# Moving the scaling of a quantised feed-forward input from VectorE to ScalarE, and its small factors to GpSimd

## The chip, the cores and the metric

The kernel runs on one core of one Trainium2 chip. The metric is the device time of one execution in microseconds (us). A core has five engines that run their own instruction streams in program order and meet only at semaphores: TensorE (PE in the profile; its weight loads are PEld), VectorE (DVE), ScalarE (ACT), GpSimd (POOL) and SyncE (SP).

## The reference

Eight sequences of 128 tokens with 128 features go through two layers of gated cross attention and feed-forward. The change touches the first feed-forward, whose weights and activations are quantised:

```python
x = x + tanh(g_xattn[0]) * L0_xattn(layernorm(x), ctx, ctx, ...)
x = x + tanh(g_ffn[0])   * L0_ffn(layernorm(x), w_gate, w_up, w_down)
x = x + tanh(g_xattn[1]) * L1_xattn(layernorm(x), ctx, ctx, ...)
x = x + tanh(g_ffn[1])   * L1_ffn(layernorm(x), ...)          # 16 experts, top 2, and a shared one

def _act_quant(x):                       # one scale for each token
    scale = 127.0 / clip(max(abs(x), axis=-1), 1e-05)
    return clip(round(x * scale), -128.0, 127.0) / scale
def _bitlinear(x, w):
    return einsum('bsi,oi->bso', _act_quant(x), _weight_quant(w))
# L0_ffn(x) = bitlinear(silu(bitlinear(x, w_gate)) * bitlinear(x, w_up), w_down)
```

## The kernel before, in words

Each engine's program is written out by hand, and that order is the schedule. Sequences are numbered 0 to 7 and go through the input side of the feed-forward in two halves, s = 0 (sequences 0 to 3) and s = 1 (4 to 7), 128 tokens of a sequence on the 128 partitions.

For a half, `x_quantize(s)` on VectorE takes the normalised input `f_xn`, finds the largest magnitude of each token (L798), turns it into the dequantisation factor and its reciprocal (L801, L804), makes two small factors `f_deq` for the gate and the up projection (L805, L806), multiplies the half by the reciprocal into `f_t` (L808), and rounds it into bfloat16 `f_xq` by adding and taking away a large constant, MAGIC (L811). TensorE transposes `f_xq` into PSUM (`xq_transposes`, L1312), ScalarE copies that to `f_xqT` (`xqT_copy`, L541), and `gate_up(n)` on TensorE multiplies by the quantised weights (L1326).

For each sequence n, ScalarE applies silu (L547), VectorE's `ffn(n)` makes the product h (L860), its largest magnitude (L863), the factor (L866), the reciprocal (L869) and the output factor `f_ah[:, n, 3:4]` (L873). ScalarE scales h with MAGIC added (`hidden_scale`, L555), TensorE transposes it in float32 (`h_transposes`, L1335), ScalarE takes MAGIC away (`hT_copy`, L561), TensorE projects down (`down`, L1348), and VectorE's `ffn_residual(n)` (L847) adds the result, times the output factor, into x.

Around the first half, the attention of sequence 7 ends: ScalarE's last exponential (L479), TensorE's last `heads` (L1238), and on ScalarE a load of the silu table (L536) just ahead of `xqT_copy(0)`. On TensorE `xq_transposes(0)` is followed by `keys_times_queries(0)` (L1120), a product for the second layer, and then `gate_up(0)`.

Half 1 is normalised on GpSimd (L365), after the statistics of sequence 7 went through VectorE (L684) and GpSimd's `rstd_of` (L280, L283). `keep_busy` (L1051) on TensorE are products that nobody reads.

Of the kernel before, what the change touches and what calls it, by code (L numbers as in the profile page):

```python
# [20 lines left out]
BF16 = mybir.dt.bfloat16  # L21
ALU = mybir.AluOpType
ACT = mybir.ActivationFunctionType
AX = mybir.AxisListType

B, S, D = 8, 128, 128
# [5 lines left out]
HALF = 4  # L32
# [9 lines left out]
MAGIC = 1.5 * 2.0 ** 23  # L42
# [13 lines left out]
def build(nc, x, ctxT, aw, fw, lw, sel, ew, out):  # L56
    es = ExitStack()
    with es:
        def sb(name, shape, dt=F32):
            return es.enter_context(nc.sbuf_tensor(name, shape, dt))  # L60
# [6 lines left out]
        class Bank:  # L67
# [9 lines left out]
        bank = [Bank(i) for i in range(8)]  # L77
# [8 lines left out]
        identb = sb("identb", [128, 128], BF16)  # L86
# [11 lines left out]
        ident = a[:, A_ID:A_ID + 128]  # L98
# [4 lines left out]
        W = HALF * 128  # L103
# [14 lines left out]
        magic = sb("magic", [128, 2])  # L118
# [9 lines left out]
        fclip = sb("fclip", [128, 3])  # L128
        fscale = sb("fscale", [128, 3])
        fdown = sb("fdown", [128, 1])  # L130
# [2 lines left out]
        kxf = sb("ffn_work", [128, 5 * B * D])  # L133
        f_xn = kxf[:, 0:B * D]
        f_t = kxf[:, B * D:2 * B * D]
        f_xq = sb("f_xq", [128, B * D], BF16)
        f_a = sb("f_a", [128, 3, B])
        f_deq = sb("f_deq", [128, 2, B])
        f_xqT = sb("f_xqT", [128, B * S], BF16)
        f_sil = kxf[:, 2 * B * D:3 * B * D].rearrange("p (u n) -> p u n", u=2)  # L140
        f_h = kxf[:, 3 * B * D:4 * B * D].rearrange("p (u n) -> p u n", u=2)
        f_ah = sb("f_ah", [128, B, 4])
# [37 lines left out]
            a_xn proj proj_out km_ok qm_ok  # L180
            gbo_ok gbo3_ok x_bo x_bo3 a_S a_mx a_hi a_mid a_mT a_mTs a_T a_exp a_PV a_rl a_on a_y a_res
            w_abs w_sum w_mean w_clip w_scale w_deq w_r32 w_clipd w_q
            f_xn0 f_xn1 f_xstep f_deqr f_xqr f_xqTp f_xqTs f_gp f_up f_silr f_hr f_hstep f_htr
            f_hTp f_hTs f_yp f_res
            k3s v3s n3r t3p t3s s3p m3r s3r p3r l3r r3r pn3r pt3p pt3s y3p x3r
            n4r t4p t4s lgp lgs r_top r_both r_two r_rest r_chosen r_le r_th r_wt r_split wTp wTs
# [1 line left out]
        sm = {n: sem(n) for n in names}  # L188
# [35 lines left out]
        def tok(t, n, w=128):  # L224

            return t[:, bass.ts(n, w)]
# [5 lines left out]
        def down_bank(n):  # L232

            return bank[6 if n >= HALF else 6 + n % 2]
# [2 lines left out]

            return (NC - 1) * (k // NC) + min(k % NC, NC - 2)

        XSTEPS = 4  # L240
        STEPS2 = 4


        @block.sync
# [14 lines left out]
        def _(pool):  # L259
# [16 lines left out]
            def rstd_of(r, s):  # L276

                hs = slice(s * HALF, (s + 1) * HALF)
                pool.wait_ge(sm[f"ln_mv{s}"], HALF * (r + 1))
                nc.gpsimd.tensor_scalar(ve[:, hs], mv[:, :].rearrange("p (b t) -> p b t", t=2)[:, hs, 1], EPS, None,  # L280
                                        ALU.add).then_inc(sm[f"ln_ve{s}"], 1)
                pool.wait_ge(sm[f"ln_ve{s}"], r + 1)
                nc.gpsimd.tensor_tensor(rstd[:, hs], ve[:, hs], mhalf[:, hs], ALU.pow).then_inc(sm[f"ln_rstd{s}"], 1)  # L283
# [74 lines left out]
            rstd_of(1, 0)  # L358

            nc.gpsimd.memset(wT[:, :], 0.0).then_inc(sm["wT_zero"], 1)  # L360
            rstd_of(1, 1)
            pool.wait_ge(sm["ln_rstd1"], 2)

            for b in range(HALF, B):
                last = nc.gpsimd.tensor_scalar(tok(f_xn, b), tok(x_all, b), mv[:, 2 * b:2 * b + 1], rstd[:, b:b + 1],  # L365
                                               ALU.subtract, ALU.mult)
            last.then_inc(sm["f_xn1"], 1)
            pool.wait_ge(sm["gbo3_ok"], 1)

            def bias_into_x(s):  # L370

                pool.wait_ge(sm["n3r"], s + 1)
                xs = x_all[:, s * W:(s + 1) * W].rearrange("p (b d) -> p b d", d=D)
                nc.gpsimd.tensor_tensor(xs, xs, gbo3[:, :].unsqueeze(1).to_broadcast([128, HALF, D]),
                                        ALU.add).then_inc(sm["x_bo3"], 1)

            for s in range(2):
                rstd_of(2, s)
                bias_into_x(s)
                rstd_of(3, s)  # L380


        @block.scalar
        def _(act):
# [90 lines left out]
            def exp(n, p):  # L475
                act.wait_ge(sm["a_T"], 4 * n + 2 * p + 2)
                if n:
# [18 lines left out]
                                 scale=tg[:, 1:2]).then_inc(sm["gbo3_ok"], 1)  # L496
# [41 lines left out]

            def xqT_copy(s):
                act.wait_ge(sm["f_xqTp"], s + 1)  # L540
                nc.scalar.activation(f_xqT[:, s * W:(s + 1) * W], bank[4 * (1 - s)][:, :].bitcast(BF16)[:, 0:W],  # L541
                                     ACT.Copy).then_inc(sm["f_xqTs"], 1)

            def silu(n):
                u = n % 2
# [4 lines left out]
            def hidden_scale(n):  # L550
                u = n % 2
                act.wait_ge(sm["f_hstep"], STEPS2 * n + 3)
                if n >= 2:
# [48 lines left out]
                                     ACT.Copy).then_inc(sm["wTs"], 1)  # L602


            xqT_copy(0)
            act.wait_ge(sm["f_deqr"], 2)
            silu(0)
# [11 lines left out]
            hT_copy(1)  # L619


            xqT_copy(1)
            act.wait_ge(sm["f_deqr"], 4)
            silu(4)
# [51 lines left out]
        def _(dve):  # L676
            V = nc.vector
# [113 lines left out]
            def x_quantize(s):  # L791

                hs = slice(s * HALF, (s + 1) * HALF)
                at = lambda k: XSTEPS * s + k - 1
                cols = lambda t: t[:, s * W:(s + 1) * W]
                seqs = lambda t: cols(t).rearrange("p (b d) -> p b d", d=D)
                dve.wait_ge(sm[f"f_xn{s}"], 1)
                V.tensor_reduce(f_a[:, 0, hs], seqs(f_xn), AX.X, ALU.max,  # L798
                                apply_absolute_value=True).then_inc(sm["f_xstep"], 1)
                dve.wait_ge(sm["f_xstep"], at(2))  # L800
                V.tensor_scalar(f_a[:, 1, hs], f_a[:, 0, hs], QMIN, 1.0 / 127.0, ALU.max, ALU.mult)\  # L801
                    .then_inc(sm["f_xstep"], 1)
                dve.wait_ge(sm["f_xstep"], at(3))
                V.reciprocal(f_a[:, 2, hs], f_a[:, 1, hs]).then_inc(sm["f_xstep"], 1)  # L804
                V.tensor_scalar(f_deq[:, 0, hs], f_a[:, 1, hs], fclip[:, 0:1], None, ALU.mult).then_inc(sm["f_deqr"], 1)  # L805
                V.tensor_scalar(f_deq[:, 1, hs], f_a[:, 1, hs], fclip[:, 1:2], None, ALU.mult).then_inc(sm["f_deqr"], 1)  # L806
                dve.wait_ge(sm["f_xstep"], at(4))
                V.tensor_tensor(seqs(f_t), seqs(f_xn), f_a[:, 2, hs].unsqueeze(2).to_broadcast([128, HALF, D]),  # L808
                                ALU.mult).then_inc(sm["f_xstep"], 1)
                dve.wait_ge(sm["f_xstep"], at(5))  # L810
                V.tensor_scalar(cols(f_xq), cols(f_t), MAGIC, MAGIC, ALU.add, ALU.subtract).then_inc(sm["f_xqr"], 1)  # L811

            for n in range(B):
                top(n, 0)
# [29 lines left out]

            def ffn_residual(n):
                dve.wait_ge(sm["f_yp"], n + 1)
                V.scalar_tensor_tensor(tok(x_all, n), down_bank(n)[:, 0:D], f_ah[:, n, 3:4], tok(x_all, n),  # L847
                                       ALU.mult, ALU.add).then_inc(sm["f_res"], 1)

# [4 lines left out]
            def ffn(n, before2):  # L854

                u = n % 2
                at = lambda k: STEPS2 * n + k
                dve.wait_ge(sm["f_up"], n + 1)
                dve.wait_ge(sm["f_silr"], n + 1)
                V.scalar_tensor_tensor(f_h[:, u, :], bank[3 + u][:, :], f_deq[:, 1, bass.ds(n, 1)], f_sil[:, u, :],  # L860
                                       ALU.mult, ALU.mult).then_inc(sm["f_hr"], 1)
                dve.wait_ge(sm["f_hr"], n + 1)
                V.tensor_reduce(f_ah[:, n, 0:1], f_h[:, u, :], AX.X, ALU.max,  # L863
                                apply_absolute_value=True).then_inc(sm["f_hstep"], 1)
                dve.wait_ge(sm["f_hstep"], at(1))
                V.tensor_scalar(f_ah[:, n, 1:2], f_ah[:, n, 0:1], QMIN, 1.0 / 127.0, ALU.max, ALU.mult)\  # L866
                    .then_inc(sm["f_hstep"], 1)
                dve.wait_ge(sm["f_hstep"], at(2))
                V.reciprocal(f_ah[:, n, 2:3], f_ah[:, n, 1:2]).then_inc(sm["f_hstep"], 1)  # L869
                if before2:  # L870
                    ffn_residual(n - 2)
                    ffn_stats(n - 2)
                V.tensor_scalar(f_ah[:, n, 3:4], f_ah[:, n, 1:2], fdown[:, 0:1], None,  # L873
                                ALU.mult).then_inc(sm["f_hstep"], 1)


            def layer1_normalize(r, dst, s, done):
# [79 lines left out]
                                ALU.subtract).then_inc(sm["r_split"], 1)  # L957


            dve.wait_ge(sm["w_deq"], 1)  # L960
            dve.wait_ge(sm["ld_l"], 16)
            ffn(0, False)
            residual(B - 1)
# [3 lines left out]
            ffn(2, True)  # L967
            x_quantize(1)
            ffn(3, True)


            ffn(4, False)
            ffn_residual(2)
            ffn_stats(2)
            dve.wait_ge(sm["f_hstep"], STEPS2 * HALF)
            ffn_residual(3)
            ffn_stats(3)
            aggregate(2, 0)
# [5 lines left out]
            ffn_stats(5)  # L984
            softmax3_normalize(0)
            ffn(7, False)
            dve.wait_ge(sm["f_hstep"], STEPS2 * B)
            ffn_residual(6)
            ffn_stats(6)
            residual3(0)  # L990
# [54 lines left out]
        def _(pe):  # L1045
# [262 lines left out]
            def xq_transposes(s):  # L1308
                pe.wait_ge(sm["f_xqr"], s + 1)
                for b in range(s * HALF, (s + 1) * HALF):  # L1310
                    c = b - s * HALF
                    last = nc.tensor.transpose(bank[4 * (1 - s)][:, :].bitcast(BF16)[:, c * S:(c + 1) * S],  # L1312
                                               f_xq[:, b * D:(b + 1) * D], identb[:, :])
                last.then_inc(sm["f_xqTp"], 1)

            pe.wait_ge(sm["proj_out"], J_KQ)
# [293 lines left out]
```

## Time and profile before

| what | value |
|---|---|
| median of 3 runs | 176.9 us (176.38 to 177.18) |
| the profiled execution | 176.89 us |
| its span, first to last instruction | 174.1 us |
| granted TensorE clock over the span | 1.000 |

The profiled execution is 2.8 us longer than its span, which is time before the first and after the last instruction; it stands at the median of the three runs. Times within the span count from its first instruction.

### The profile page before, as it was taken

Reading aid. Unit: us, or ns where it says so; the run is one execution under the profiler, and the core shown is the slowest. Engines: PE = TensorE matmul, PEld = TensorE weight load, DVE = VectorE, ACT = ScalarE, POOL = GpSimd, SP = SyncE. Lnnn points to the kernel's source line nnn. Section 1 sums busy time; section 2 is a strip of 40 time slices with the busy share of each in tenths; the row PEclk is TensorE's granted clock in tenths of the full one; section 3 lists DMA queues with packets and bytes.
Section 4 is the critical chain, followed back from the end, with each engine's and each line's share of the span. In section 5 each row is a group of like instructions: output and inputs, shape, how many; then the busy total and the mean of one; then the engine's idle time right before and its main releaser. Section 6 shows DMA issues by size and latency. Waiting matters only on the chain.

```text
span 174.1 us, 5053 instructions
## 1 busy us (share of the span) xinstructions
PE 157.6 (91%) x2114; PEld 109.2 (63%) x2114; DVE 122.7 (71%) x353; ACT 79.8 (46%) x138; POOL 44.7 (26%) x63
## 2 busy tenths in 40 slices
PE   7878799999999989986788899999999989999993
PEld 5545568776666656664556677466676655667572
DVE  0589857757787979689797796759666685644453
ACT  1356575663654646773948641556122312221210
POOL 7825938977050000090041006100011000000000
PEclk9999999999999999999999999999999999999999
DMA  5987000000000000000000000000000000100001
GB/s 137 404 301 326 4 4 6 4 4 8 4 4 4 0 4 4 0 2 4 0 0 0 4 0 0 0 2 4 0 0 0 0 4 2 60 0 0 0 0 60
DMA packets 1894, 5.90 MB, mean 34 GB/s; under 512 B 208, under 2 KB 592, under 8 KB 1744
## 3 DMA queue, kind: packets, MB, share of 16 engines
q1 hardware_dynamic: 1152, 4.01, 6.4%
q10 hardware_dynamic: 720, 1.57, 2.6%
q8 instruction: 16, 0.26, 0.6%
q14 instruction: 6, 0.05, 0.1%
HBM read 5.06 MB, written 0.52 MB: 32 GB/s over the span
## 4 chain that ended last, share of the span: by engine, by line
PE 64%; DVE 17%; ACT 10%; issue 4%; DMA 2%; POOL 1%; DVEq 0%; ACTq 0%
PE banks L1436 10%; PE banks L1411 10%; PE banks L1414 10%; PE banks L1163 4%; DVE xn L692 3%; PE banks L1140 3%; DVE banks L770 2%; ACT pT L479 2%; PE banks L1424 2%; PE banks L1238 2%; DMA x_all<-in_x 2%; ACT ffn_work L555 2%; ACT f_hqT L561 2%; PE banks L1202 2%; PE banks L1051 2%
## 5 line engine op out<-in xcount | busy, mean ns | idle before, releaser
L1436 PEld LDWEIGHTS banks<-ews,rest 128*128 128x128 f32 x160 | 20.6, 191 | 7.8 <-issue 7.7
L770 DVE TENSOR_REDUCE banks<-banks 128x4 f32<-128x512 f32 (+1 forms) x32 | 17.4, 626 | 9.8 <-PE banks L1170 9.6
L1051 PE MATMUL banks<-idle 128*128 128x256 bf16 x158 | 22.1, 285 | 1.2 <-DVE idle L678 1.2
L655 ACT ACTIVATE full<-banks 128x512 f32<-128x512 f32 x20 | 11.9, 593 | 21.9 <-PE banks L1411 21.9
L280 POOL TENSOR_SCALAR ve<-mv 128x4 f32<-128x4 f32 x8 | 1.9, 238 | 74.9 <-DVE mv L684 74.9
L1436 PE MATMUL banks<-ews,rest 128*128 128x128 f32 x160 | 21.0, 275 | 0.0
L1411 PE MATMUL banks<-nT,ews 128*128 128x512 f32 x40 | 20.6, 597 | 0.0
L1009 DVE TENSOR_TENSOR xnT<-full,banks 128x512 f32<-128x512 f32 x20 | 13.7, 683 | 9.6 <-PE banks L1414 7.3
L1414 PE MATMUL banks<-nT,ews 128*128 128x512 f32 x40 | 20.4, 592 | 0.0
L1051 PEld LDWEIGHTS banks<-idle 128*128 128x128 bf16 x158 | 16.0, 102 | 4.8 <-DVE idle L678 1.2
L1021 DVE TENSOR_TENSOR rest<-xnT,banks 128x512 f32<-128x512 f32 x20 | 13.7, 687 | 5.2 <-PE banks L1424 4.6
L479 ACT ACTIVATE pT<-banks 128x768 f32<-128x768 f32 x16 | 12.9, 807 | 5.2 <-PE banks L1218 4.7
L1414 PEld LDWEIGHTS banks<-nT,ews 128*128 128x128 f32 x40 | 7.6, 190 | 9.6 <-issue 9.3
L472 ACT ACTIVATE mT<-banks 64x192 bf16<-64x192 f32 x16 | 5.2, 324 | 17.5 <-PE banks L1206 17.5
L1180 PE MATMUL banks<-qm,kT 32*64 32x256 f32 x128 | 10.6, 400 | 0.0
L1163 PE MATMUL banks<-km,qT 32*64 32x256 f32 x128 | 10.0, 400 | 0.4 <-ACT qT L404 0.4
L1238 PE MATMUL banks<-pT,vz 128*32 128x128 f32 (+1 forms) x256 | 8.6, 252 | 0.1
L283 POOL TENSOR_TENSOR rstd<-ve,mhalf 128x4 f32<-128x4 f32 x8 | 8.3, 1041 | 0.7
L1238 PE MATMUL banks<-pT,ob 128*32 128x128 f32 (+1 forms) x256 | 8.2, 246 | 0.0
L1411 PEld LDWEIGHTS banks<-nT,ews 128*128 128x128 f32 x40 | 7.3, 190 | 0.7
L750 DVE RECIPROCAL rl<-banks 128x128 f32<-128x128 f32 x8 | 7.6, 948 | 0.0
L555 ACT ACTIVATE ffn_work<-ffn_work,magic,f_ah 128x512 f32<-128x512 f32 x8 | 6.5, 809 | 2.4 <-DVE f_ah L869 2.4
(182 smaller groups left out, 320.1 us busy)
## 6 DMA issues: line engine op xcount, KB each, us to landing
ews<-in_ew SPq DMA_DIRECT2D x1, 1928.5 KB, 8.4
fws<-in_fw SPq DMA_DIRECT2D x1, 768.0 KB, 8.1
cT<-in_ctxT ACTq DMA_DIRECT2D x2, 256.0 KB, 5.5
x_all<-in_x SPq DMA_DIRECT2D x2, 256.0 KB, 4.8
lws<-in_lw ACTq DMA_DIRECT2D x1, 449.0 KB, 8.5
sels<-in_sel ACTq DMA_DIRECT2D x1, 320.0 KB, 8.8
a<-in_aw ACTq DMA_DIRECT2D x1, 256.0 KB, 5.1
out_x<-x_all SPq DMA_DIRECT2D x1, 256.0 KB, 2.0
```

The source lines that it names most:

```text
L479: nc.scalar.activation(pT[:, 2 * p:2 * p + 2, :], banks[p][:, :].rearrange("p (g k) -> p g k", g=2)[:, :, 0:JW], ACT.Exp, scale=SCALE).the ...
L655: nc.scalar.activation(e_sil[:, k % 2, :], bank[k % 2][:, :], ACT.Silu).then_inc(sm["e_silr"], 1)
L770: V.tensor_reduce(group_max(p)[:, u, :, :], scored[:, :, :, keys], AX.X, ALU.max).then_inc(sm["a_mx"], 1)
L1009: V.tensor_tensor(e_t[:, u, :], e_sil[:, u, :], bank[2 + u][:, :], ALU.mult).then_inc(sm["e_tr"], 1)
L1021: V.tensor_tensor(e_h[:, u, :], e_t[:, u, :], bank[4 + spread_of(k) % 2][:, :], ALU.mult).then_inc(sm["e_hr"], 1)
L1051: mm(bank[t][:, 0:2 * S], idle[:, 0:128], idle[:, :], start=True, stop=True)
L1163: mm(by_pair(bank[j][side(t), 0:JW])[:, :, 0:S], qT[strip(j), n * S + HB:(n + 1) * S], km[strip(j), n, t:HG:2, :], start=False, stop=True, ...
L1180: mm(by_pair(bank[j][side(t), 0:JW])[:, :, 0:S], kT[strip(j), n * S:n * S + HB], qm[strip(j), n, t:HG:2, :], start=False, stop=False, skip ...
L1238: last = mm(bank[6 + n % 2][strip(g), out0 + u * HB:out0 + S], held, probs, start=(values and p == 0 and u == 0), stop=(p == 1), skip_grou ...
L1411: mm(bank[u][:, :], expert(c)[0], nT4[:, s, :], start=True, stop=True).then_inc(sm["e_gp"], 1)
L1414: mm(bank[2 + u][:, :], expert(c)[1], nT4[:, s, :], start=True, stop=True).then_inc(sm["e_up"], 1)
L1436: last = mm(bank[t][:, b * D:(b + 1) * D], e_h[:, u, b * S:(b + 1) * S], expert(c)[2], start=(c == 0 and (b == 0 or s == 1 and b == 2)), s ...
```

## The change

VectorE no longer makes `f_deq`, the scaled `f_t`, the rounded `f_xq` and the output factors. ScalarE makes `f_t` with MAGIC added, one instruction for each sequence (`x_scaled`), in float32; TensorE transposes that with the float32 identity; `xqT_copy` takes MAGIC away while it copies to bfloat16. GpSimd makes `f_deq` (`input_scales`) and the output factors (`down_scale`), at written places between its other work.

```diff
-        f_xq = sb("f_xq", [128, B * D], BF16)
...
-        XSTEPS = 4
-        STEPS2 = 4
+        XSTEPS = 3
+        STEPS2 = 3
...
+            def input_scales(s):
+                hs = slice(s * HALF, (s + 1) * HALF)
+                pool.wait_ge(sm["w_clip"], 1)
+                pool.wait_ge(sm["f_xstep"], XSTEPS * s + 2)
+                for m in range(2):
+                    nc.gpsimd.tensor_scalar(f_deq[:, m, hs], f_a[:, 1, hs], fclip[:, m:m + 1], None,
+                                            ALU.mult).then_inc(sm["f_deqr"], 1)
+            def down_scale(n):
+                pool.wait_ge(sm["f_hstep"], STEPS2 * n + 2)
+                nc.gpsimd.tensor_scalar(f_ah[:, n, 3:4], f_ah[:, n, 1:2], fdown[:, 0:1], None,
+                                        ALU.mult).then_inc(sm["f_hd"], 1)
+            input_scales(0)
+            pool.wait_ge(sm["w_deq"], 1)
+            down_scale(0)
             rstd_of(1, 1)
             pool.wait_ge(sm["ln_rstd1"], 2)
+            down_scale(1)
...
             last.then_inc(sm["f_xn1"], 1)
+            down_scale(2)
+            input_scales(1)
+            down_scale(3)
+            down_scale(4)
...
             def xqT_copy(s):
                 act.wait_ge(sm["f_xqTp"], s + 1)
-                nc.scalar.activation(f_xqT[:, s * W:(s + 1) * W], bank[4 * (1 - s)][:, :].bitcast(BF16)[:, 0:W],
-                                     ACT.Copy).then_inc(sm["f_xqTs"], 1)
+                nc.scalar.activation(f_xqT[:, s * W:(s + 1) * W], bank[4 * (1 - s)][:, :], ACT.Identity,
+                                     bias=magic[:, 1:2]).then_inc(sm["f_xqTs"], 1)
+
+            def x_scaled(s):
+                act.wait_ge(sm["f_xstep"], XSTEPS * (s + 1))
+                for b in range(s * HALF, (s + 1) * HALF):
+                    last = nc.scalar.activation(tok(f_t, b), tok(f_xn, b), ACT.Identity,
+                                                scale=f_a[:, 2, b:b + 1], bias=magic[:, 0:1])
+                last.then_inc(sm["f_xqr"], 1)
...
+            x_scaled(0)
             xqT_copy(0)
...
+            x_scaled(1)
             xqT_copy(1)
...
-                V.tensor_scalar(f_deq[:, 0, hs], f_a[:, 1, hs], fclip[:, 0:1], None, ALU.mult).then_inc(sm["f_deqr"], 1)
-                V.tensor_scalar(f_deq[:, 1, hs], f_a[:, 1, hs], fclip[:, 1:2], None, ALU.mult).then_inc(sm["f_deqr"], 1)
-                dve.wait_ge(sm["f_xstep"], at(4))
-                V.tensor_tensor(seqs(f_t), seqs(f_xn), f_a[:, 2, hs].unsqueeze(2).to_broadcast([128, HALF, D]),
-                                ALU.mult).then_inc(sm["f_xstep"], 1)
-                dve.wait_ge(sm["f_xstep"], at(5))
-                V.tensor_scalar(cols(f_xq), cols(f_t), MAGIC, MAGIC, ALU.add, ALU.subtract).then_inc(sm["f_xqr"], 1)
...
             def ffn_residual(n):
                 dve.wait_ge(sm["f_yp"], n + 1)
+                dve.wait_ge(sm["f_hd"], n + 1)
...
-                V.tensor_scalar(f_ah[:, n, 3:4], f_ah[:, n, 1:2], fdown[:, 0:1], None,
-                                ALU.mult).then_inc(sm["f_hstep"], 1)
...
-            dve.wait_ge(sm["w_deq"], 1)
+            dve.wait_ge(sm["f_deqr"], 2)
...
+            dve.wait_ge(sm["f_deqr"], 4)
...
-                    last = nc.tensor.transpose(bank[4 * (1 - s)][:, :].bitcast(BF16)[:, c * S:(c + 1) * S],
-                                               f_xq[:, b * D:(b + 1) * D], identb[:, :])
+                    last = nc.tensor.transpose(bank[4 * (1 - s)][:, c * S:(c + 1) * S],
+                                               f_t[:, b * D:(b + 1) * D], ident)
```

ScalarE at the end of the attention, before: the last exponential, the load of the silu table with the small instruction that asks for it, then the copy of the transposed input and silu of sequences 0 and 1. The words in brackets are the semaphores that an instruction waits for.

```order
L479 ACTIVATE pT<-banks 128x768 [waits a_PV,a_T]
L536 ACT_TABLE_LOAD
L536 ACTIVATE table<-tg 128x1
L541 ACTIVATE f_xqT<-banks 128x512 [waits f_xqTp]
L547 ACTIVATE ffn_work<-banks,f_deq 128x512 [waits f_gp,f_deqr]
L547 ACTIVATE ffn_work<-banks,f_deq 128x512 [waits f_gp]
```

The same place in the changed kernel:

```order
L506 ACTIVATE pT<-banks 128x768 [waits a_PV,a_T]
L563 ACT_TABLE_LOAD
L563 ACTIVATE table<-tg 128x1
L574 ACTIVATE ffn_work<-ffn_work,magic,f_a 128x128 [waits f_xstep]
L574 ACTIVATE ffn_work<-ffn_work,magic,f_a 128x128 x3
L568 ACTIVATE f_xqT<-banks,magic 128x512 [waits f_xqTp]
L581 ACTIVATE ffn_work<-banks,f_deq 128x512 [waits f_gp,f_deqr]
```

The four scaling instructions stand behind the table load and ahead of the copy.

GpSimd around the normalisation of half 1 (L365, in the changed kernel L383), before:

```order
L280 TENSOR_SCALAR ve<-mv 128x4 [waits ln_mv1]
L283 TENSOR_TENSOR rstd<-ve,mhalf 128x4 [waits ln_ve1]
L365 TENSOR_SCALAR ffn_work<-x_all,mv,rstd 128x128 [waits ln_rstd1]
L365 TENSOR_SCALAR ffn_work<-x_all,mv,rstd 128x128 x3
L280 TENSOR_SCALAR ve<-mv 128x4 [waits ln_mv0,gbo3_ok]
```

And changed:

```order
L366 TENSOR_SCALAR f_deq<-f_a,fclip 128x4 [waits f_xstep,w_clip]
L366 TENSOR_SCALAR f_deq<-f_a,fclip 128x4
L372 TENSOR_SCALAR f_ah<-f_ah,fdown 128x1 [waits f_hstep,w_deq]
L279 TENSOR_SCALAR ve<-mv 128x4 [waits ln_mv1]
L282 TENSOR_TENSOR rstd<-ve,mhalf 128x4 [waits ln_ve1]
L372 TENSOR_SCALAR f_ah<-f_ah,fdown 128x1 [waits f_hstep,ln_rstd1]
L383 TENSOR_SCALAR ffn_work<-x_all,mv,rstd 128x128 x4
L372 TENSOR_SCALAR f_ah<-f_ah,fdown 128x1 [waits f_hstep]
L366 TENSOR_SCALAR f_deq<-f_a,fclip 128x4 [waits f_xstep,w_clip]
L366 TENSOR_SCALAR f_deq<-f_a,fclip 128x4
L372 TENSOR_SCALAR f_ah<-f_ah,fdown 128x1 [waits f_hstep] x2
```

An output factor, that of sequence 1, now stands between `rstd` and the normalisation of half 1.

## Rows read from the trace of the kernel before

**Rows 1.** The page, chain that ended last: its shares by engine.

```profile
PE 64%; DVE 17%; ACT 10%; issue 4%; DMA 2%; POOL 1%; DVEq 0%; ACTq 0%
```

**Rows 2.** The chain in order of time, 55 to 100 us: start, length, what.

```profile
67.50 0.87 PE banks L1238 x32
...
72.74 0.11 DVE f_ah L873
...
81.25 0.41 PE banks L1312 x4
...
82.34 0.60 PE banks L1326 x2
```

**Rows 3.** Timeline of ScalarE: start, length, line, tiles, idle before and its releaser.

```profile
15.46 0.39 ACT L493 ACTIVATE gbo<-a,tg 128x128 f32<-128x128 f32 x1
15.75 0.39 ACT L495 ACTIVATE gbo<-lws,tg 128x128 f32<-128x128 f32 x1
...
67.47 1.28 ACT L536 ACT_TABLE_LOAD   x1
...
68.87 0.58 ACT L541 ACTIVATE f_xqT<-banks 128x512 bf16<-128x512 bf16 x1
```

**Rows 4.** Timeline of TensorE, 68 to 77 us, same columns.

```profile
68.30 0.40 PE L1312 MATMUL banks<-identb,f_xq 128*128 128x128 bf16 x4
68.54 1.08 PE L1120 MATMUL banks<-kb,lws 128*128 128x512 f32 x2
69.59 0.59 PE L1326 MATMUL banks<-fq,f_xqT 128*128 128x512 bf16 x2
...
75.95 0.60 PE L1335 MATMUL banks<-a,ffn_work 128*128 128x128 f32 x4
76.39 0.93 PE L1051 MATMUL banks<-idle 128*128 128x256 bf16 x7
```

**Rows 5.** Timeline of VectorE, 66 to 81 us, same columns.

```profile
66.42 0.18 DVE L804 RECIPROCAL f_a<-f_a 128x4 f32<-128x4 f32 x1
66.51 0.20 DVE L805 TENSOR_SCALAR f_deq<-f_a,fclip 128x4 f32<-128x4 f32 x1
...
67.81 0.35 DVE L756 SCALAR_TENSOR_TENSOR x_all<-banks,tg,x_all 128x128 f32<-128x128 f32 x1
...
70.89 0.75 DVE L860 SCALAR_TENSOR_TENSOR ffn_work<-banks,f_deq,ffn_work 128x512 f32<-128x512 f32 x1 [1.17 <-PE banks L1326]
...
75.25 0.15 DVE L866 TENSOR_SCALAR f_ah<-f_ah 128x1 f32<-128x1 f32 x1
...
78.80 0.68 DVE L798 TENSOR_REDUCE f_a<-ffn_work 128x4 f32<-128x512 f32 x1
...
79.71 0.18 DVE L804 RECIPROCAL f_a<-f_a 128x4 f32<-128x4 f32 x1
```

**Rows 6.** ScalarE's groups by line and shape: busy us, mean ns, idle before.

```profile
L555 ACT ACTIVATE ffn_work<-ffn_work,magic,f_ah 128x512 f32<-128x512 f32 x8 | 6.5, 809 | 2.4 <-DVE f_ah L869 2.4
L561 ACT ACTIVATE f_hqT<-banks,magic 128x512 bf16<-128x512 f32 x8 | 5.4, 678 | 1.6 <-PE banks L1335 1.6
...
L443 ACT ACTIVATE qm<-qT,a 128x512 f32<-128x512 f32 x2 | 1.3, 714 | 0.0
```

**Rows 7.** Timeline of GpSimd, 74 to 79 us.

```profile
73.95 0.23 POOL L280 TENSOR_SCALAR ve<-mv 128x4 f32<-128x4 f32 x1 [22.03 <-DVE mv L684]
74.27 1.04 POOL L283 TENSOR_TENSOR rstd<-ve,mhalf 128x4 f32<-128x4 f32 x1
75.42 3.13 POOL L365 TENSOR_SCALAR ffn_work<-x_all,mv,rstd 128x128 f32<-128x128 f32 x4
```

**Rows 8.** TensorE's waits: in total us, times, the longest.

```profile
PE banks L1051 <- DVE idle L678: 1.2, 1, 1.2
```

**Rows 9.** Two stretches: length, busy PE, PEld, DVE, ACT, POOL, then PEclk.

```profile
68.00:72.00 4.00, 3.92 (x36) 1.82 (x25) 2.73 (x6) 3.37 (x7) 0.00 (x0) 1.00 0.00 0
...
80.00:84.00 4.00, 2.86 (x23) 1.77 (x20) 3.83 (x12) 1.77 (x3) 0.00 (x0) 1.00 0.00 0
```

More of the change, by code:

```diff
@@ L182, in build @@
             w_abs w_sum w_mean w_clip w_scale w_deq w_r32 w_clipd w_q
-            f_xn0 f_xn1 f_xstep f_deqr f_xqr f_xqTp f_xqTs f_gp f_up f_silr f_hr f_hstep f_htr
+            f_xn0 f_xn1 f_xstep f_deqr f_hd f_xqr f_xqTp f_xqTs f_gp f_up f_silr f_hr f_hstep f_htr
             f_hTp f_hTs f_yp f_res
@@ L375, in bias_into_x @@
                                         ALU.add).then_inc(sm["x_bo3"], 1)
[L377 to L380, printed above, removed]
+            rstd_of(2, 0)
+            down_scale(5)
+            bias_into_x(0)
+            down_scale(6)
+            down_scale(7)
+            rstd_of(3, 0)
+            rstd_of(2, 1)
+            bias_into_x(1)
+            rstd_of(3, 1)
         @block.scalar
@@ L974, in _ @@
             ffn_stats(2)
-            dve.wait_ge(sm["f_hstep"], STEPS2 * HALF)
             ffn_residual(3)
@@ L986, in _ @@
             ffn(7, False)
-            dve.wait_ge(sm["f_hstep"], STEPS2 * B)
             ffn_residual(6)
```

## The prediction

> **What bounds the kernel now.** I read the chain that ended last first. Its shares by engine [rows 1] have TensorE at 64%, but that is an average over stages: in the stage of the experts, the last third, TensorE holds the chain and the change touches nothing. So I followed the chain in order of time through the stage that the change does touch, and looked for what releases each step.
>
> Half 0 starts like this. The attention's last products run on TensorE from 67.50 for 0.87 us [rows 2], so to 68.37. The input to transpose is long ready: VectorE has the reciprocal at 66.42 + 0.18 = 66.60 and is through with scaling and rounding when it starts its next work at 67.81 [rows 5]. TensorE starts the transposes at 68.30, the second layer's product behind them at 68.54, and `gate_up(0)` at 69.59 [rows 4]. ScalarE starts its copy at 68.87, the moment the table load (67.47, 1.28 us) and its small instruction let it, and ends it at 69.45 [rows 3], before TensorE gets there. VectorE then sits idle for 1.17 us until the first product h at 70.89 [rows 5]. The reader should see that in half 0 VectorE's scaling lies under the attention's end, and that ScalarE is the engine that comes free last, save TensorE.
>
> Half 1 is different. Its largest magnitudes start on VectorE at 78.80, the reciprocal ends at 79.71 + 0.18 = 79.89 [rows 5], and from there scaling, rounding, transposes, copy and `gate_up(4)` follow one another without slack: transposes at 81.25, `gate_up(4)` at 82.34 [rows 2]. Everything behind it hangs on silu of sequence 4, because ScalarE takes its work in written order.
>
> **Prices.** *Scaling on ScalarE.* No row has a 128x128 instruction with both a scale and a bias from memory. One with a scale alone takes 0.39 us, and the next starts 0.29 us after it [rows 3]. At 512 columns the second such operand takes 809 - 714 = 95 ns [rows 6]. So I take 0.485 us for one, 0.29 + 0.095 = 0.385, say 0.39, from start to start, and 3 x 0.39 + 0.485 = 1.66 us for a half. Bounds: if the second operand costs nothing, 3 x 0.29 + 0.39 = 1.26; if nothing overlaps, 4 x 0.485 = 1.94. VectorE's version, from its first small factor at 66.51 to its next work at 67.81, is 1.30 [rows 5].
>
> [...]
>
> *Float32 transposes.* The hidden transposes of the same shape start at 75.95 and let the next product start at 76.39, 0.44 us; the bfloat16 ones take 68.54 - 68.30 = 0.24 [rows 4]. To their end it is 0.60 or more against 0.40, so 0.20 more for both who wait for them.
>
> *The copy* of float32 with a bias takes 0.68 us [rows 6] against 0.58 [rows 3].
>
> *Small factors on GpSimd.* One takes about what the 128x4 instruction takes, 0.23 us [rows 7]. `input_scales(0)` can run from 66.4 on, when GpSimd has been idle for many us (22.03 us before 73.95 [rows 7]); it is done by 67.0, and silu waits past 70. So it costs nothing. If GpSimd were not idle there it would cost up to 0.5. The only factor in a tight place is that of sequence 1: GpSimd's `rstd` ends at 74.27 + 1.04 = 75.31 and the normalisation starts at 75.42, while the number that the factor needs ends at 75.25 + 0.15 = 75.40 [rows 5, 7]. All the others are made many instructions before VectorE's residual wants them.
>
> *Taken from VectorE:* 1.30 us per half, and 0.11 us for each of eight output factors [rows 2]; worth something only where VectorE is what is waited for.
>
> **Half 0.** The four scalings take the place of the copy behind the table load: 68.87 + 1.66 = 70.53, with the hand-over 70.57. TensorE, which takes work in order and was free at 68.37, stands idle for 2.20 us. Its transposes let `keys_times_queries(0)` start at 70.57 + 0.44 = 71.01, and `gate_up(0)` follows 69.59 - 68.54 = 1.05 later, at 72.06. The copy would allow 70.57 + 0.60 + 0.04 + 0.68 + 0.05 = 71.94, hand-overs included, so TensorE's own queue is the later by 0.12. Against 69.59 the start is **2.47 us late**. VectorE's saving of 1.30 is no help: it falls into the wait before 70.89, which grows from 1.17 to 3.6.
>
> Up to the statistics of sequence 7 the chain runs through VectorE (h, its maximum, the residual and statistics of sequence 7), and loses the 0.11 of one output factor: 2.36 late. GpSimd's `rstd` then ends at 75.31 + 2.36 = 77.67, and the factor of sequence 1 has its input at 75.40 + 2.36 = 77.76. With a hand-over of 0.10 and the 0.23 us of the factor the normalisation starts at about 78.07 instead of 75.42, and ends 3.13 later at 81.20. VectorE's maximum for half 1 starts at 81.24 instead of 78.80: **2.44 late**. The other way to it, over the first down projection, is 2.36 late less another 0.11, so GpSimd's way is the later.
>
> **Half 1.** The reciprocal ends 79.89 - 78.80 = 1.09 after the maximum starts, at 82.33. ScalarE is idle then. 82.36 + 1.66 = 84.02 for the scaling; transposes at 84.06, their end seen by ScalarE at 84.06 + 0.64 = 84.70; copy to 85.38; `gate_up(4)` at 85.43 against 82.34: **3.09 late**, 0.65 of it made here. VectorE gets to h of sequence 3 some 1.3 us earlier than it would, but what comes of it, `hidden_scale(3)`, stands behind silu(4) on ScalarE, and VectorE waits for the same silu.
>
> From there on the two shifts are carried to the end. The stage behind it goes through ScalarE and TensorE and down projections; the output factors taken from VectorE there lie beside waits for other engines. No transfer or fixed time stands in that stretch to soak the delay up. Sum: 176.89 + 2.47 - 0.03 + 0.65 = **180.0 us**, made against the profiled execution's own time, which is the median of the runs shown (176.9) to 0.01.
>
> **The rivals.**
> [...]
> 2. *Part of the first delay is regained* in half 0, because ScalarE and TensorE have other work (the copies for the second layer, and products that nobody reads) that could slide into waits. That would give some 1 us back: **179.0**. Against it: all of it stands behind `gate_up(0)` in the same written order.
> 3. *Faster: VectorE is the bound of the stage.* It is busy 3.83 of 4 us at 80 to 84 [rows 9]. If what holds the chain there were VectorE's queue, the change would give back 2 x 1.30 + 8 x 0.11 = 3.5 us: **173.4**. It decides for this if the first scaling ended before 68.37, when TensorE comes free; ScalarE would have to run it ahead of the table load. Against it: the written order, and the idle 1.17 us in half 0.
> 4. *No change:* both delays hidden, **176.9**. It needs a slack of 3 us behind half 1, and I see none.
>
> **How the numbers follow.** My forecast has 0.73, the clock 0.10, the regained part 0.10, faster 0.04, no change 0.03. The forecast's own bounds: scaling at 1.26 takes 0.40 from each half, 179.2; at 1.94 it adds 0.28 to each, 180.6; the scatter of the runs shown, 0.4 either way, makes that 178.8 to 181.0. For 8 in 10 I reach a little towards the regained part and the clock: 178.6 to 181.4. Half a per cent, 0.9 us, is about what a measurement can tell from no change. Slower has the forecast, the clock and nearly all of the regained case: 0.90. Same: 0.05, faster: 0.05.
>
> **What would show it.** In the changed profile: four ScalarE instructions of about 0.485 us right behind the table load; TensorE idle for some 2.2 us before the first float32 transposes; `gate_up(0)` near 72.1, VectorE's idle before the first h near 3.6; the normalisation of half 1 starting behind a small factor near 78.1; `gate_up(4)` near 85.4; and the stage of the experts of the same length, 3.1 us later. It would be wrong if ScalarE's scaling came out far from 1.66, if the granted clock fell under 1.00, or if the shift at `gate_up(4)` were not found again at the end.

## The result

The changed kernel is slower: a median of 181.12 us against 177.04 in the runs taken together with it, a ratio of 1.0216 with a 95% interval of 1.0183 to 1.0250, which is clear of no change. Six more executions, beside the experiments below, gave 181.01 against 176.98, 1.0201 (1.0164 to 1.0239). The forecast was 180.0, in a range of 178.6 to 181.4: the direction and the range held, and the likeliest value was 1.1 us too low.

The ten executions of the changed kernel fall into three kinds, by the granted clock of TensorE over the span:

| mean granted clock | executions | span, us | time, us |
|---|---|---|---|
| 1.00 | 3 | 177.4 to 177.5 | 179.3 to 181.0 |
| 0.99 | 3 | 177.8 to 178.5 | 179.8 to 181.3 |
| 0.981 | 4 | 179.4 | 181.1 to 181.4 |

The kernel before has spans of 173.9 to 174.5 and clocks of 0.997 to 1.00 in all of its executions. So there are two losses: 3.4 us of span that are there at full clock too, and up to 2.0 us more in executions in which the clock falls. The profiled execution (179.5 us, span 177.5) is of the first kind, and shows only the first loss.

### The profile page after: what moved, and what is told of

The parts are those of the page before. It is cut to its first block, busy times and chain, and to the rows that moved or that the text cites. A ratio compares the mean times of both kernels' runs of the same rounds, so it can differ in the third digit from the quotient of the medians.

```text
span 177.5 us, 5059 instructions
## 1 busy us (share of the span) xinstructions
PE 157.6 (89%) x2106; PEld 109.8 (62%) x2114; DVE 119.4 (67%) x337; ACT 83.4 (47%) x146; POOL 48.3 (27%) x75
## 4 chain that ended last, share of the span: by engine, by line
PE 62%; DVE 16%; ACT 12%; issue 5%; POOL 3%; DMA 2%; DVEq 0%; POOLq 0%; ACTq 0%
PE banks L1438 10%; PE banks L1463 10%; PE banks L1441 10%; PE banks L1190 4%; DVE xn L728 3%; PE banks L1167 3%; DVE banks L806 2%; ACT pT L506 2%; DMA x_all<-in_x 2%; ACT ffn_work L574 2%; PE banks L1265 2%; POOL ffn_work L383 2%; PE banks L1451 2%; PE banks L1229 2%; PE banks L1078 2%
## 5 line engine op out<-in xcount | busy, mean ns | idle before, releaser
L1078 PE MATMUL banks<-idle 128*128 128x256 bf16 x158 | 22.6, 289 | 1.2 <-DVE idle L714 1.2
L1441 PEld LDWEIGHTS banks<-nT,ews 128*128 128x128 f32 x40 | 7.6, 190 | 9.6 <-issue 9.3
L890 DVE SCALAR_TENSOR_TENSOR ffn_work<-banks,f_deq,ffn_work 128x512 f32<-128x512 f32 x8 | 5.9, 740 | 5.8 <-PE banks L1353 3.7
L372 POOL TENSOR_SCALAR f_ah<-f_ah,fdown 128x1 f32<-128x1 f32 x8 | 2.4, 300 | 22.7 <-DVE f_ah L896 22.5
```

The costliest lines, as they stand in the source:

```text
L1078: mm(bank[t][:, 0:2 * S], idle[:, 0:128], idle[:, :], start=True, stop=True)
L1441: mm(bank[2 + u][:, :], expert(c)[1], nT4[:, s, :], start=True, stop=True).then_inc(sm["e_up"], 1)
```

## The profile after

The shares of the chain by engine: ScalarE grew from 10% to 12%, and GpSimd from 1% to 3% [rows 1].

```profile
PE 62%; DVE 16%; ACT 12%; issue 5%; POOL 3%; DMA 2%; DVEq 0%; POOLq 0%; ACTq 0%
```

The chain in order of time, 62 to 112 us of the changed kernel: start, length, what.

```profile
67.49 1.28 ACT L563
...
68.99 1.55 ACT ffn_work L574 x4
70.54 0.14 issue
70.67 0.63 PE banks L1339 x4
71.30 0.86 PE banks L1147 x2
...
73.46 0.76 DVE ffn_work L890
...
78.03 0.31 POOL f_ah L372
78.34 3.15 POOL ffn_work L383 x4
...
81.52 0.70 DVE f_a L834
...
82.65 1.66 ACT ffn_work L574 x4
...
84.36 0.67 PE banks L1339 x4
...
85.05 0.70 ACT f_xqT L568
```

The reader should see the path that the prediction laid out: table load, four scalings, float32 transposes, the second layer's product L1147, and, one stage on, GpSimd's small factor L372 ahead of its normalisation L383, then ScalarE's scaling of half 1. None of these steps on ScalarE and GpSimd was on the chain before; there the maximum of half 1 followed VectorE's own residual of the first down projection.

TensorE's timeline shows the waits that came with it: start, length, line, and in brackets the idle time before and who ended it.

```profile
67.88 0.51 PE L1265 MATMUL banks<-pT,ob 128*32 128x128 f32 x16
70.67 0.63 PE L1339 MATMUL banks<-a,ffn_work 128*128 128x128 f32 x4 [2.28 <-ACT ffn_work L574]
71.14 1.02 PE L1147 MATMUL banks<-kb,lws 128*128 128x512 f32 x2
...
84.36 0.66 PE L1339 MATMUL banks<-a,ffn_work 128*128 128x128 f32 x4 [1.10 <-ACT ffn_work L574]
86.02 0.38 PE L1353 MATMUL banks<-fq,f_xqT 128*128 128x512 bf16 x1 [1.01 <-ACT f_xqT L568]
```

Of `gate_up(4)` only the second product is recorded here, at 86.02; the wait of 1.01 is some 0.2 too long for that reason. The wait ahead of the first transposes, which started without one at 68.30 before [rows 4], is now 2.28 us. Ahead of the second transposes and of `gate_up(4)` the kernel before waited 0.45 and 0.69 us; these are now 1.10 and about 0.8:

```profile
81.25 0.40 PE L1312 MATMUL banks<-identb,f_xq 128*128 128x128 bf16 x4 [0.45 <-DVE f_xq L811]
82.34 0.60 PE L1326 MATMUL banks<-fq,f_xqT 128*128 128x512 bf16 x2 [0.69 <-ACT f_xqT L541]
```

ScalarE's four scalings are 1.64 us behind the table load, and 1.65 in half 1:

```profile
68.89 1.64 ACT L574 ACTIVATE ffn_work<-ffn_work,magic,f_a 128x128 f32<-128x128 f32 x4
...
82.65 1.65 ACT L574 ACTIVATE ffn_work<-ffn_work,magic,f_a 128x128 f32<-128x128 f32 x4 [0.83 <-DVE f_a L840]
```

Silu of sequence 4, on which the rest hangs, starts at 82.82 in the kernel before and at 86.28 in the changed one:

```profile
82.82 0.69 ACT L547 ACTIVATE ffn_work<-banks,f_deq 128x512 f32<-128x512 f32 x1 [0.54 <-PE banks L1326]
```

```profile
86.28 0.69 ACT L581 ACTIVATE ffn_work<-banks,f_deq 128x512 f32<-128x512 f32 x1 [0.54 <-remote]
```

VectorE, which the change relieves, waits longer where it waited before, 3.72 us ahead of the first h instead of 1.17 [rows 5], and has new waits: 0.29 us ahead of the maximum of half 1, for GpSimd, and 2.13 us ahead of the h of sequence 4, for silu.

```profile
73.46 0.75 DVE L890 SCALAR_TENSOR_TENSOR ffn_work<-banks,f_deq,ffn_work 128x512 f32<-128x512 f32 x1 [3.72 <-PE banks L1353]
...
81.52 0.69 DVE L834 TENSOR_REDUCE f_a<-ffn_work 128x4 f32<-128x512 f32 x1 [0.29 <-POOL ffn_work L383]
...
87.10 0.75 DVE L890 SCALAR_TENSOR_TENSOR ffn_work<-banks,f_deq,ffn_work 128x512 f32<-128x512 f32 x1 [2.13 <-ACT ffn_work L581]
```

## The experiments

Spans are compared between executions with a clock of 0.997 or more, unless the text says otherwise; the kernel before has 174.0 there in the median. Each version ran beside the kernel before on the same chip, and ratios are to those runs; not all versions ran on one chip.

**The changed kernel again** (`after_again`), without an edit.

> The changed kernel once more, beside the others on one chip. Theory: the written order costs 3.4 us of span (2.58 in half 0, 0.74 in half 1 and some 0.2 by the output factor ahead of the normalisation), and TensorE's wait of 2.28 us before the first transposes lets the granted clock fall in some executions, which costs 1 to 2 us more in those: runs from 179.5 to 181.5, those above 180.5 with a clock under 1.00. Rival: the spread is time outside the span, and the clock does not go with it.

Measured: 179.3 to 181.2 us, with clocks of 1.00 once, 0.99 twice and 0.981 three times; the spans go with the clock (177.4; 177.8 and 178.0; 179.4). The times less so: from an execution's time 1.7 to 2.9 us lie outside the span, so 180.93 was measured at 0.99 and, among the first four executions, 180.96 at 1.00. The theory of the clock holds for the spans; that each run above 180.5 has a low clock holds for these six, but not for that one. Stretches of the profiled execution, with busy time of PE, PEld, DVE, ACT, POOL and then the granted clock:

```profile
85.00:86.00 1.00, 0.48 (x3) 0.29 (x4) 0.00 (x0) 0.46 (x1) 0.00 (x0) 1.00 0.00 0
86.00:87.00 1.00, 1.00 (x8) 0.82 (x7) 0.17 (x1) 0.99 (x2) 0.00 (x0) 0.67 0.00 0
87.00:88.00 1.00, 1.00 (x4) 0.18 (x2) 0.97 (x2) 1.00 (x3) 0.00 (x0) 0.50 0.00 0
88.00:89.00 1.00, 1.00 (x6) 0.85 (x5) 0.61 (x3) 0.55 (x1) 0.30 (x1) 0.50 0.00 0
89.00:90.00 1.00, 1.00 (x9) 0.80 (x8) 0.00 (x0) 0.76 (x2) 0.00 (x0) 0.63 0.00 0
```

The clock is at 0.50 from about 86.3 to 89.7, right behind the two waits of half 1 (here 1.08 and 0.78 us, with 0.66 us of transposes between them). What it does to one product can be read in the same trace: `gate_up(5)` takes 1.06 us in place of 0.59.

```profile
87.09 1.06 PE L1353 MATMUL banks<-fq,f_xqT 128*128 128x512 bf16 x2
```

**TensorE's wait of half 0 filled** (`fill_gap`).

```diff
             pe.wait_ge(sm["proj_out"], J_KQ)
+            keep_busy(0, 18)
             xq_transposes(0)
```

> 18 products that nobody reads are put on TensorE ahead of the first transposes of the scaled input, about 1.9 us, to end just before ScalarE's scaling does. Theory: the span of the profile stays at 177.5 within 0.2, the granted clock is 1.00 in every execution, and the median falls by 0.5 to 1.5 us to about 180. Rival (the clock has nothing to do with the gap): median and clocks as in the changed kernel, about 181.

Measured: 179.08 us (178.97 to 180.11), ratio 1.0123 (1.0096 to 1.0150). No execution is at 0.981 any more; four are at 0.998 or above with spans of 177.2 to 177.4, and two at 0.99 with 178.1 and 178.4. So the filled wait costs nothing and the fall behind it is gone, but the expectation of 1.00 everywhere was wrong: half 1 has a fall of its own. The profiled execution, one of the two at 0.99, shows it behind the unfilled waits of half 1, from about 86.2 to 89.6 us, with a clock of 1.00 in half 0:

```profile
87.00:88.00 1.00, 1.00 (x7) 0.80 (x6) 0.63 (x1) 1.00 (x3) 0.00 (x0) 0.50 0.00 0
```

The median fell by 1.9 us against the changed kernel beside it, more than the 0.5 to 1.5 expected.

**Both halves' waits filled** (`fill_both`).

```diff
+            keep_busy(0, 18)
             xq_transposes(0)
...
-            keep_busy(0, 9)
+            keep_busy(0, 19)
             xq_transposes(1)
+            pe.wait_ge(sm["f_silr"], 3)
+            keep_busy(1, 7)
```

> The changed kernel with TensorE's waits of both halves filled: 18 products that nobody reads ahead of the first transposes, 10 more ahead of the second, 7 between the second transposes and gate_up(4). Theory (the granted clock falls behind either half's waits): clock 1.00 in every execution, spans of 177.3 to 177.6, median about 179.1 with no run above 179.8. Rival (half 1's fall has another cause): some executions at 0.99 with 178.0 to 178.4 as with half 0 filled alone.

Measured: 179.11 us (179.00 to 179.35), ratio 1.0125 (1.0106 to 1.0144); all five executions at 1.00, spans 177.2 to 177.6. The six executions of `fill_both_factor1` below, with the same waits filled, have 0.998 to 1.00 as well. That settles the second loss: it is the clock, behind the waits of either half, and 35 products that nobody reads take it away. The first loss, 3.4 us of span, stays whole.

**Half 0 scaled by VectorE** (`half0_vector`).

In `x_quantize(s)`, behind the reciprocal, VectorE gets the scaling; ScalarE's call goes.

```diff
+                if s in (0,):
+                    dve.wait_ge(sm["f_xstep"], XSTEPS * (s + 1))
+                    for b in range(s * HALF, (s + 1) * HALF):
+                        last = V.tensor_scalar(tok(f_t, b), tok(f_xn, b), f_a[:, 2, b:b + 1], MAGIC,
+                                               ALU.mult, ALU.add)
+                    last.then_inc(sm["f_xqr"], 1)
...
-            x_scaled(0)
             xqT_copy(0)
```

> Half 0 is scaled by VectorE again, four instructions that multiply and add MAGIC, in float32; all else as changed. Theory: the scaling ends before 68 us, under the end of the attention; gate_up(0) starts 0.24 us later than in the kernel before (float32 transposes) instead of 2.58, the delay of half 1 stays at 0.74 and about 0.2: span about 175.2, time about 178.0, clock 1.00. Rival (half 1 and the small factors make the delay, half 0 is hidden): time at 180 or above.

Measured: 177.39 us (177.02 to 178.14), ratio 1.0027 (1.0009 to 1.0045); spans 175.0 to 175.3, and 175.6 to 175.9 in the six executions of twelve with a clock of 0.99. So, from the medians at full clock, 177.4 and 175.15, about 2.3 of the 3.4 us are half 0's scaling on ScalarE. The clock of 1.00 that was expected came in only half of the executions; the profiled one, at 0.99, falls from about 83.5 to 86.9 us, in half 1. VectorE needs 0.87 us for the scaling, from 66.39, under the end of the attention:

```profile
66.18 0.18 DVE L839 RECIPROCAL f_a<-f_a 128x4 f32<-128x4 f32 x1
66.39 0.87 DVE L843 TENSOR_SCALAR ffn_work<-ffn_work,f_a 128x128 f32<-128x128 f32 x4
```

```profile
69.59 0.59 PE L1358 MATMUL banks<-fq,f_xqT 128*128 128x512 bf16 x2
```

`gate_up(0)` starts 3.41 us behind the start of the reciprocal here and 3.17 in the kernel before (69.59 and 66.42 [rows 4, 5]): the 0.24 that was expected from the float32 transposes. Starts are compared with an earlier instruction because the time axes of two executions can differ by some 0.2 us before the change acts (the reciprocal starts at 66.18 here and at 66.42 there).

**Half 1 scaled by VectorE** (`half1_vector`): the same edit with `s in (1,)`, and `x_scaled(1)` taken out.

> Half 1 is scaled by VectorE again, four instructions that multiply and add MAGIC, in float32; half 0 stays on ScalarE. Theory: the delay at gate_up(0) stays at 2.58, the way from the reciprocal to gate_up(4) comes back to within 0.1 of the kernel before, so the span falls by about 0.65 to 176.9 and the time by as much. Rival (half 1 is hidden behind other waits): the span stays at 177.5.

Measured: 179.10 us (178.59 to 180.88), ratio 1.0141 (1.0094 to 1.0188); spans 176.6 in the three executions with a clock of 0.997 or more, 177.5 to 177.9 in the three at 0.988 and 0.99. So half 1's scaling on ScalarE is 0.8 us of the 3.4, for an expected 0.65. The profiled execution, the one at 0.988, has one fall, behind the wait of half 0; taking the other two to be of the same kind, which no trace shows, that fall costs 0.9 to 1.3. TensorE's timeline, and two stretches with the granted clock:

```profile
70.52 0.72 PE L1344 MATMUL banks<-a,ffn_work 128*128 128x128 f32 x4 [2.28 <-ACT ffn_work L574]
71.03 1.92 PE L1152 MATMUL banks<-kb,lws 128*128 128x512 f32 x2
72.74 1.06 PE L1358 MATMUL banks<-fq,f_xqT 128*128 128x512 bf16 x2
```

```profile
71.00:72.00 1.00, 1.00 (x4) 0.38 (x2) 0.00 (x0) 0.69 (x1) 0.00 (x0) 0.50 0.00 0
72.00:73.00 1.00, 1.00 (x3) 0.26 (x2) 0.00 (x0) 0.00 (x0) 0.00 (x0) 0.50 0.00 0
```

The second layer's product takes 1.92 us here and 1.02 in the changed kernel's profile above, behind the same wait of 2.28.

**Half 0 scaled by ScalarE, but earlier** (`scaled_early`).

The first piece stands in VectorE's program, in the attention's loop, and the call behind that loop goes; the others stand in ScalarE's, in its loop and behind it, where `x_scaled` now takes the first and the last sequence.

```diff
+                if n == B - 1:
+                    x_quantize(0)
                 top(n, 1)
...
                 exp(n, 0)
+                if n == B - 1:
+                    x_scaled(0, 2)
                 max_copy(n, 1)
...
+            x_scaled(2, 4)
             exp(B - 1, 1)
...
-            x_scaled(0)
             xqT_copy(0)
```

> Half 0's maximum, factor and reciprocal stand on VectorE ahead of the last maxima of the attention, where it waits for TensorE, and its four scalings on ScalarE in the two waits around the last copy of maxima, ahead of the last exponential and the table load; half 1 as changed. Theory (the loss of half 0 is the place behind the table load, not ScalarE's price): the scaling is done before TensorE comes free, gate_up(0) starts 0.2 to 0.4 later than in the kernel before, no wait of 2.28 us: span at full clock 175.0 to 175.3, time about 177.5. Rival (ScalarE has not the time in that stretch and delays the attention): 0.5 to 1.5 us more than that.

Measured: 177.44 us (176.99 to 178.07), ratio 1.0033 (1.0018 to 1.0049); spans 175.0 to 175.3 at full clock, as with VectorE. ScalarE's timeline has both pairs in its own waits, and the copy right behind the table load again:

```profile
63.80 0.87 ACT L513 ACTIVATE ffn_work<-ffn_work,magic,f_a 128x128 f32<-128x128 f32 x2
65.03 0.33 ACT L499 ACTIVATE mT<-banks 64x192 bf16<-64x192 f32 x1 [0.36 <-PE banks L1237]
65.38 0.88 ACT L513 ACTIVATE ffn_work<-ffn_work,magic,f_a 128x128 f32<-128x128 f32 x2
66.58 0.81 ACT L506 ACTIVATE pT<-banks 128x768 f32<-128x768 f32 x1 [0.33 <-PE banks L1249]
...
68.94 0.69 ACT L579 ACTIVATE f_xqT<-banks,magic 128x512 bf16<-128x512 f32 x1
```

So half 0's loss is the place in ScalarE's order, not the engine: the same 1.75 us of ScalarE, ahead of the last exponential, give the same span as VectorE's scaling.

**The output factor of sequence 1 behind the normalisation** (`factor1_behind`), and the same with both waits filled (`fill_both_factor1`).

```diff
             pool.wait_ge(sm["ln_rstd1"], 2)
-            down_scale(1)
...
             last.then_inc(sm["f_xn1"], 1)
+            down_scale(1)
             down_scale(2)
```

> The changed kernel, with the output factor of sequence 1 behind the normalisation of half 1 on GpSimd instead of ahead of it. Theory: the normalisation starts when its reciprocal square root is there, 0.5 us earlier, until the first down projection's residual on VectorE is the later; the span at full clock falls by 0.2 to 0.3 to 177.15 to 177.25. Rival (the factor lies under another wait): 177.4 as before.

Measured: 179.97 us (179.45 to 181.32), ratio 1.0171 (1.0144 to 1.0198). All six executions had a clock of 0.99, with spans of 177.5 to 178.7, so the size could not be read; that is why it was taken again at full clock.

> Both of TensorE's waits filled, so that the clock stays up, and the output factor of sequence 1 behind the normalisation of half 1: the size of that one wait. Theory: the maximum of half 1 starts 0.2 to 0.3 us earlier against its reciprocal's chain than with the waits filled alone, spans of 177.0 to 177.2 where those were 177.2 to 177.6. Rival (the first down projection's residual on VectorE is as late anyway): spans of 177.2 to 177.6.

Measured: 178.88 us (178.76 to 178.90) against 179.11 with the waits filled alone, spans 177.0 to 177.2 against 177.2 to 177.6. The two ran on different chips, where the kernel before has 176.96 and 176.99. GpSimd and VectorE with the factor ahead of the normalisation (`fill_both`; its first h starts at 73.35):

```profile
77.92 0.31 POOL L372 TENSOR_SCALAR f_ah<-f_ah,fdown 128x1 f32<-128x1 f32 x1 [0.28 <-DVE f_ah L896]
78.21 3.15 POOL L383 TENSOR_SCALAR ffn_work<-x_all,mv,rstd 128x128 f32<-128x128 f32 x4
```

```profile
81.39 0.69 DVE L834 TENSOR_REDUCE f_a<-ffn_work 128x4 f32<-128x512 f32 x1 [0.28 <-POOL ffn_work L383]
```

and behind it (first h at 73.37):

```profile
77.77 3.14 POOL L382 TENSOR_SCALAR ffn_work<-x_all,mv,rstd 128x128 f32<-128x128 f32 x4
```

```profile
81.06 0.67 DVE L834 TENSOR_REDUCE f_a<-ffn_work 128x4 f32<-128x512 f32 x1
```

The normalisation starts 0.44 earlier and the maximum 0.33; there VectorE comes straight from the residual, so the other way has become the later. The one small instruction is worth 0.3 us.

**The small factors alone** (`factors_only`): both halves scaled and rounded by VectorE into bfloat16, as before; `f_deq` and the output factors on GpSimd, that of sequence 1 behind the normalisation. Against the kernel before, VectorE loses its three lines (their ends are left out here), and GpSimd has `input_scales` and `down_scale` as in the change, but for the last two lines here:

```diff
-                V.tensor_scalar(f_deq[:, 0, hs], ...)
-                V.tensor_scalar(f_deq[:, 1, hs], ...)
...
-                V.tensor_scalar(f_ah[:, n, 3:4], ...)
...
             last.then_inc(sm["f_xn1"], 1)
+            down_scale(1)
+            down_scale(2)
```

> VectorE scales and rounds both halves into bfloat16 again, as in the kernel before; only the small factors stay on GpSimd, that of sequence 1 behind the normalisation of half 1. Theory (scaling on ScalarE is the whole loss, the small factors are a small gain where VectorE is waited for): 0.11 less up to the normalisation of half 1, 0.15 less between its reciprocal and its scaling: span 173.7 to 173.9 against 174.05, time 0.2 to 0.4 under the kernel before, clock 1.00. Rival (waits for GpSimd's factors cost as much as VectorE's time for them): no change or up to 0.5 slower.

Measured: 176.70 us (175.56 to 176.97), ratio 0.9970 (0.9950 to 0.9991); spans 173.5 to 173.9, 173.6 in the median, and no clock under 0.997. It is the only version here that is faster than the kernel before, by 0.3%, which is at the edge of what can be told; the span, 0.4 us shorter, is at the good end of the 0.2 to 0.4 expected. GpSimd's and VectorE's timelines of it:

```profile
66.40 1.39 POOL L367 TENSOR_SCALAR f_deq<-f_a,fclip 128x4 f32<-128x4 f32 x2 [14.62 <-DVE f_a L829]
...
79.45 0.98 POOL L367 TENSOR_SCALAR f_deq<-f_a,fclip 128x4 f32<-128x4 f32 x2 [0.63 <-DVE f_a L829]
```

```profile
66.47 0.69 DVE L834 TENSOR_TENSOR ffn_work<-ffn_work,f_a 128x512 f32<-128x512 f32 x1
...
78.41 0.67 DVE L826 TENSOR_REDUCE f_a<-ffn_work 128x4 f32<-128x512 f32 x1
...
79.53 0.72 DVE L834 TENSOR_TENSOR ffn_work<-ffn_work,f_a 128x512 f32<-128x512 f32 x1
```

The maximum of half 1 starts at 78.41, 7.68 us behind the first h (70.73), instead of 7.91 (78.80 and 70.89 [rows 5]); the scaling follows its reciprocal (79.31, 0.18 us) at once, where it came 0.16 us later before.

## Why the prediction was right, and where it fell short

*The mechanism at full clock.* It is as predicted, step by step, and slightly larger at each.

- The scaling took 1.64 and 1.65 us for a predicted 1.66; 0.482 for one instruction against 0.485. The reading from the shorter operation and one more operand held.
- Half 0: transposes at 70.67 (predicted 70.57, the hand-over was 0.14 and not 0.04), the first h at 73.46, 2.57 late for a predicted 2.47. TensorE's wait was 2.28 for 2.20.
- The normalisation of half 1 began at 78.34 in the chain for a predicted 78.07 (its terms add up to 78.09). Of the 0.25 us, 0.09 came from half 0 (the factor's input was there at 77.85 for 77.76), 0.08 from the hand-over to GpSimd (0.18 for 0.10) and 0.08 from the factor (0.31 for 0.23). That this factor is in the way at all, 0.3 us, was seen from the rows and shown by the pair of runs above.
- From the maximum of half 1 to silu of sequence 4 the delay grew by 0.74 for a predicted 0.65: the maximum at 81.52 is 2.72 late, silu at 86.28 (82.82 before) 3.46.
- The end: 3.4 us of span, as at silu(4). Nothing behind gave any of it back; rival 2, part regained, is out, and so are rival 3, in which VectorE's relief counts, and rival 4, in which both delays are hidden.

The parts taken back one by one give about the same sum: 2.3 for half 0's scaling, 0.8 for half 1's and 0.3 for the factor, 3.4, less some 0.4 that the small factors gain when they stand alone. That leaves 0.4 of the 3.4. Of it 0.24 is seen at `gate_up(0)` in `half0_vector`, where only the float32 transposes and the copy are left in half 0; for the rest no run was made.

*The step that failed: the clock.* The prediction's sum has the clock at nothing, and a granted clock under 1.00 was one of its own signs of being wrong. The chances give the clock 0.10, beside the forecast's 0.73. It is not a case of its own but goes with the forecast: behind the same waits the clock is lower in most executions (seven of ten), and in the others not. What a fall costs, no row of the kernel before shows; the runs do. Behind the wait of half 0, 2.20 us in the forecast and 2.28 measured, it costs 0.9 to 1.3 us of span (`half1_vector`). The waits of half 1, 1.1 and 0.8 us, were in the prediction's own numbers (1.66 of scaling ahead of the transposes at 84.06, and 0.73 from their end at 84.70 to `gate_up(4)` at 85.43) and were not read as a risk. A fall there costs mostly 0.5 to 0.8 (the executions at 0.99 of `half0_vector` and `scaled_early`, one of the latter 1.1). Both together make about the 2.0 us between 177.4 and 179.4; no execution at 0.981 was profiled. The clock of 0.50 came behind the waits of 2.28 and of 1.1 and 0.8 us, and with these filled eleven executions had a clock of 0.998 to 1.00 over the span.

*What was luck.* Two terms that the sum has at nothing worked against each other: the clock, up to 2.0 us more, and the time outside the span, which the sum takes to stay at 2.8 us and which was mostly 0.7 to 1.1 less. At full clock throughout (`fill_both`) the median time is 179.1, 0.9 under the forecast, although the span of 177.4 is 0.2 above the 177.2 that the forecast's shifts make of 174.1; in the four executions at 0.981 the time is 181.1 to 181.4, 1.1 to 1.4 above it.

*What stays open.* That second term is not explained. The time outside the span is 2.8 us in the profiled execution before and about 3 in most of its others, but 1.7 to 2.1 in most executions of the slower versions. That is why the changed kernel's median rose by 4.0 us and not by as much as its spans with both falls (5.4), and why half 0 on VectorE, with 1.0 to 1.9 us more span, is only 0.4 us slower. No view here shows what lies outside the span, and no experiment was made on it. Nor is it shown why the clock falls in one execution and not in the next with the same waits.

## What to carry to other kernels

Taking work off an engine paid here only where that engine was waited for (0.4 us of span in `factors_only`), and what the receiving engine had in front of the new place decided the price: here that was a table load of 1.28 us, while the same work 3.5 to 5 us earlier in ScalarE's order cost 2.3 us less. A small instruction on an idle engine was likewise not free, 0.3 us, where it stood in front of a large one that was awaited (3.15 us). A new wait on TensorE had two prices here, its length (2.28 us) and what the clock did behind it (0.9 to 1.3 us more in the executions of `half1_vector` in which it fell), and since the clock fell in some executions and not in others, it takes several to know the second.

## What the runs showed of the hardware that was not expected

- A wait of 2.28 us, and a pair of 1.08 and 0.78 us with 0.66 us of transposes between, were each followed in some executions by a stretch at 0.50 of the full clock. In the profiles it lasted from about 71.0 to 74.3 us (`half1_vector`) and from about 86.3 to 89.7 (`after_again`). In the kernel before, single waits of up to 0.8 us in this stage, and the pair of 0.45 and 0.69 us around the second transposes, were followed by none (its clock over the span is 1.000).
- GpSimd's 128x4 factor takes 0.30 us in the changed kernel, but 0.7 (two in 1.39) and 0.5 (two in 0.98) in `factors_only`, where VectorE runs a 128x512 product of two operands from SBUF beside them (and, beside the end of the first two, the rounding); VectorE's 0.69 and 0.72 are hardly touched. Beside VectorE's product with a scale from memory alone (`half0_vector`) two took 0.64.
- Scaling on VectorE with MAGIC added, one instruction for each sequence (`half0_vector`), took 0.87 us for a half. That is under the 1.15 that the kernel before spends on multiplying and rounding in two, and about half of the 1.64 that ScalarE takes for the same four.
